# A new order of calls on TensorE, ScalarE, VectorE and GpSimd in a fused attention-cell and feed-forward kernel

## The diff under test

It permutes the calls in the four lists. No call is added or left out, and no function is changed. The diff, cut: the first part of TensorE's list, most of ScalarE's, the head of GpSimd's and the first part of VectorE's. What is left out are permutations by a few places of the same kind.

```diff
--- before.py
+++ after.py
@@ -590,69 +590,69 @@
             gate(1)
             turn_qk(2)
             turn_qk(3)
+            gate(2)
+            gate(3)
             turn_qk(4)
-            gate(2)
+            score(0, 0)
             turn_qk(5)
-            gate(3)
+            score(0, 1)
             turn_qk(6)
-            score(0, 0)
-            score(0, 1)
             gate(4)
             turn_qk(7)
             gate(5)
             gate(6)
             exponents(0, 0)
             exponents(0, 1)
+            gate(7)
             turn_floor(0)
-            gate(7)
             exponents(1, 0)
+            score(1, 0)
+            values(0)
             exponents(1, 1)
-            values(0)
-            score(1, 0)
+            exponents(2, 0)
             score(1, 1)
-            exponents(2, 0)
             exponents(2, 1)
             score(2, 0)
+            values(1)
+            total_weights()
             score(2, 1)
             exponents(3, 0)
-            values(1)
+            score(3, 0)
             exponents(3, 1)
-            score(3, 0)
-            score(3, 1)
             values(2)
             exponents(4, 0)
             exponents(4, 1)
-            total_weights()
+            score(3, 1)
+            score(4, 0)
+            turn_floor(1)
             values(3)
+            score(4, 1)
             exponents(5, 0)
-            exponents(5, 1)
-            score(4, 0)
-            score(4, 1)
-            turn_floor(1)
-            exponents(6, 0)
             turn_weights(0, 0)
             score(5, 0)
+            turn_weights(0, 1)
+            exponents(5, 1)
+            values(4)
             score(5, 1)
-            turn_weights(0, 1)
-            values(4)
...
@@ -908,150 +908,150 @@
 
                 act.activation(act_scratch[:], half_neg[:, 0:1], ACT.Silu)
 
+            clear_heads()
             load_gates()
+            fill_rows()
             act.preload_act_table_set("natural_log_exp_and_others")
-            clear_heads()
-            fill_keys()
-            fill_rows()
             place_gate_weights()
             copy_qk(0)
             copy_qk(1)
+            fill_keys()
             copy_qk(2)
+            copy_qk(3)
             spread_heads(0)
-            copy_qk(3)
+            log_sigmoid(0)
             copy_qk(4)
+            copy_qk(5)
+            sum_weights(0)
+            copy_qk(6)
+            floor_of(0)
+            copy_qk(7)
             spread_heads(1)
-            log_sigmoid(0)
-            copy_qk(5)
-            copy_qk(6)
-            spread_heads(2)
-            copy_qk(7)
-            spread_heads(3)
-            floor_of(0)
-            spread_heads(4)
             decays(0, 0)
             decays(0, 1)
             log_sigmoid(1)
             decays(1, 0)
+            spread_heads(2)
+            sum_weights(1)
             decays(1, 1)
-            sum_weights(0)
-            sum_weights(1)
             sum_weights(2)
             decays(2, 0)
             decays(2, 1)
+            spread_heads(3)
+            spread_heads(4)
+            floor_of(1)
             spread_heads(5)
             decays(3, 0)
+            decays(3, 1)
+            round_weights(0)
+            decays(4, 0)
             spread_heads(6)
-            decays(3, 1)
-            floor_of(1)
-            spread_heads(7)
-            decays(4, 0)
-            decays(4, 1)
-            round_weights(0)
-            decays(5, 0)
-            decays(5, 1)
-            round_weights(1)
-            copy_weights(0, 0)
-            decays(6, 0)
             norm_mid(0)
             norm_mid(1)
+            decays(4, 1)
+            round_weights(1)
+            decays(5, 0)
+            load_silu()
+            quantise_mid(0)
+            copy_weights(0, 0)
+            decays(5, 1)
+            quantise_mid(1)
             copy_weights(0, 1)
+            high(0)
             copy_weights(0, 2)
+            decays(6, 0)
+            spread_heads(7)
             copy_weights(0, 3)
-            quantise_mid(0)
-            quantise_mid(1)
-            copy_weights(1, 0)
-            high(0)
-            high(1)
             norm_mid(2)
             norm_mid(3)
+            high(1)
+            copy_weights(1, 0)
             copy_weights(1, 1)
+            decays(6, 1)
+            quantise_mid(2)
             copy_weights(1, 2)
-            decays(6, 1)
+            quantise_mid(3)
             copy_weights(1, 3)
-            quantise_mid(2)
-            quantise_mid(3)
-            decays(7, 0)
             high(2)
             high(3)
             copy_xt(0)
             copy_xt(1)
-            decays(7, 1)
+            decays(7, 0)
             copy_xt(2)
             copy_xt(3)
-            load_silu()
+            decays(7, 1)
             norm_mid(4)
             norm_mid(5)
             middle_tap(0, 0)
             middle_tap(0, 1)
-            middle_tap(0, 2)
             right_part(0, 1)
             quantise_mid(4)
             quantise_mid(5)
+            middle_tap(0, 2)
+            high(4)
             middle_tap(0, 3)
-            high(4)
             right_part(0, 3)
             high(5)
             middle_tap(0, 4)
             copy_xt(4)
             middle_tap(0, 5)
             right_part(0, 5)
+            copy_xt(5)
             middle_tap(0, 6)
-            copy_xt(5)
             silu(0, 0)
+            silu(1, 0)
             middle_tap(0, 7)
             middle_tap(1, 0)
-            silu(1, 0)
             silu(2, 0)
             middle_tap(1, 1)
+            right_part(1, 1)
...
@@ -1159,45 +1159,45 @@
                                    ALU.add).then_inc(pool_quantised, 1)
 
             first_constants()
+            more_constants()
             clear_heads()
-            more_constants()
             gate_weights()
             rstd_x(0)
+            rstd_x(1)
             copy_vals(0)
-            copy_vals(1)
-            rstd_x(1)
             finish_cell(0)
             finish_cell(1)
+            copy_vals(1)
+            rstd_mid(0)
             finish_cell(2)
-            rstd_mid(0)
             finish_cell(3)
+            low(0)
             rstd_mid(1)
-            low(0)
+            finish_cell(4)
             low(1)
-            finish_cell(4)
...
@@ -1461,8 +1461,8 @@
                 dve.scalar_tensor_tensor(out=mid[:, n, :], in0=out_bank[n], scalar=out4[:, n:n + 1], in1=mid[:, n, :],
                                          op0=ALU.mult, op1=ALU.add).then_inc(result, 1)
 
+            make_selectors()
             clear()
-            make_selectors()
             stats_x(0)
             norm_x(0)
             norm_x(1)
@@ -1470,123 +1470,122 @@
             norm_x(3)
             stats_x(1)
             norm_x(4)
+            gate_min(0)
             norm_x(5)
+            gate_sums(0)
             norm_x(6)
             norm_x(7)
-            gate_min(0)
-            gate_sums(0)
             gate_max(0)
+            floor_logs(0)
             gate_parts(0)
-            floor_logs(0)
             spread_parts(0, 0)
             spread_parts(0, 1)
-            floor_rows(0)
             weigh(0, 0)
             weigh(0, 1)
             gate_min(1)
             gate_sums(1)
             gate_max(1)
+            weigh(1, 0)
             gate_parts(1)
             row_sum(0)
-            weigh(1, 0)
+            floor_rows(0)
             normaliser(0)
-            weigh(1, 1)
             inverse(0)
             spread_parts(1, 0)
             cell_rows(0)
-            weigh(2, 0)
-            weigh(2, 1)
+            weigh(1, 1)
             cell_stats(0)
             spread_parts(1, 1)
             cell_moments(0)
...
```

More of the change, by code:

```diff
@@ L624, in _ @@
             exponents(4, 1)
-            total_weights()
+            score(3, 1)
+            score(4, 0)
+            turn_floor(1)
             values(3)
+            score(4, 1)
             exponents(5, 0)
-            exponents(5, 1)
-            score(4, 0)
-            score(4, 1)
-            turn_floor(1)
-            exponents(6, 0)
             turn_weights(0, 0)
             score(5, 0)
+            turn_weights(0, 1)
+            exponents(5, 1)
+            values(4)
             score(5, 1)
-            turn_weights(0, 1)
-            values(4)
+            exponents(6, 0)
             turn_weights(0, 2)
+            score(6, 0)
             turn_weights(0, 3)
-            score(6, 0)
+            exponents(6, 1)
+            values(5)
             turn_weights(1, 0)
-            values(5)
             turn_weights(1, 1)
-            turn_weights(1, 2)
-            exponents(6, 1)
-            turn_weights(1, 3)
             score(6, 1)
             exponents(7, 0)
+            turn_weights(1, 2)
+            turn_weights(1, 3)
+            values(6)
             turn_ffn_in(0)
             turn_ffn_in(1)
-            exponents(7, 1)
-            values(6)
+            score(7, 0)
             turn_ffn_in(2)
             turn_ffn_in(3)
-            score(7, 0)
```

(135 more changed lines are left out.)

## What the kernel has to compute

```python
log_f = log_sigmoid(fg); cs = cumsum(log_f, axis=1)      # fg, ig = gates of [q, k, v]
log_D = where(mask, cs[:, :, None] - cs[:, None, :], -inf) + ig[:, None, :]
D_mat = exp(log_D - max(log_D, -1))
C = einsum('hsd,htd->hst', qh, kh) / sqrt(DH) * D_mat
normalizer = maximum(abs(C.sum(-1)), exp(-max_log_D))
h = einsum('hst,htd->hsd', C / (normalizer + EPS), vh)
x = x + (h - mu) / sqrt(var + LN_EPS) * ln_scale         # mu, var over the 256 features
h = bit_linear(layernorm(x), w1)                         # 256 -> 1024
h = silu(depthwise_conv1d(h, conv_w, conv_b))            # 3 taps along the tokens
x = x + bit_linear(h, w2)                                # 1024 -> 256
```

## Baseline

| | before |
|---|---|
| time, median of 2 runs | 117.05 us (116.75 to 117.34) |
| time of the profiled execution | 116.27 us |
| span of the profiled core | 114.5 us (cores 113.4 to 114.5) |
| TensorE matmul busy | 101.6 us (89%) |
| ScalarE busy | 95.7 us (84%) |
| VectorE busy | 90.2 us (79%) |
| GpSimd busy | 54.1 us (47%) |
| granted TensorE clock | 0.997 to 1.0 on all cores |
| chain of waits by engine | TensorE 35%, VectorE 32%, ScalarE 14%, DMA 6%, GpSimd 5%, issue 5% |

### One profiled run, no edit

How to read it: one execution, slowest core, us unless ns; L and a number is a source line. 1 busy time by engine, 2 the same in 40 slices (tenths; PEclk the granted TensorE clock), 3 DMA queues, 4 the chain that set the end, 5 groups by cost and what they waited for, 6 DMA issues and landing times.

```text
span 114.5 us, 2147 instructions; the slowest of 8 cores (113.4 to 114.5 us)
## 1 busy us (share of the span) xinstructions
PE 101.6 (89%) x693; PEld 74.6 (65%) x693; DVE 90.2 (79%) x242; ACT 95.7 (84%) x185; POOL 54.1 (47%) x97
## 2 busy tenths in 40 slices
PE   0985989996999999999999999898878899998990
PEld 0984966744837687458967465265556687997880
DVE  1515943863999988998999899999999999998141
ACT  0895299999999998984999998799999999996540
POOL 7807940000000776976987613566144938540600
PEclk9999999999999999999999999999999999999999
DMA  1979996000000000000000000000000000011222
GB/s 22 238 202 346 292 288 151 1 4 3 3 1 3 4 7 0 0 3 0 0 0 0 6 3 0 0 0 0 6 0 0 0 3 0 6 43 48 92 93 96
DMA packets 7187, 5.62 MB, mean 49 GB/s; under 512 B 2680, under 2 KB 6904, under 8 KB 7176
## 3 DMA queue, kind: packets, MB, share of 16 engines
q1 hardware_dynamic: 7072, 5.43, 16.5%
q10 hardware_dynamic: 104, 0.05, 0.4%
HBM read 4.39 MB, written 1.05 MB: 48 GB/s over the span
## 4 chain that ended last, share of the span: by engine, by line
PE 35%; DVE 32%; ACT 14%; DMA 6%; POOL 5%; issue 5%; ACTq 1%; DVEq 0%; POOLq 0%
ACT q_heads L793 7%; PE score L479 6%; DMA hid<-in_fgate_w 6%; PE bank L493 6%; DVE hid L1423 6%; PE bank L564 5%; DVE hid L1430 3%; PE bank L581 3%; ACT qk L760 3%; DVE mx L1437 3%; DVE cmat L1315 3%; DVE xn L1412 2%; PE hidden L527 2%; PE bank L403 2%; DVE mx L1396 2%
## 5 line engine op out<-in xcount | busy, mean ns | idle before, releaser
L493 PEld LDWEIGHTS bank<-vals,cmat 128*128 128x128 f32 x128 | 15.3, 192 | 1.3 <-issue 0.5
L1103 POOL TENSOR_SCALAR ve<-mv 128x1 f32<-128x1 f32 (+2 forms) x14 | 3.0, 217 | 26.9 <-DVE mv L1359 23.5
L479 PE MATMUL score<-q_heads,qk 128*128 128x512 f32 x32 | 15.6, 603 | 0.0
L493 PE MATMUL bank<-vals,cmat 128*128 128x33 f32 x128 | 15.2, 273 | 0.0
L793 ACT ACTIVATE q_heads<-qk 32x256 f32<-32x256 f32 x32 | 13.2, 412 | 0.4
L527 PE MATMUL hidden<-xt,w1t 128*128 128x256 f16 (+1 forms) x64 | 11.5, 312 | 1.8 <-DVE hid L1430 1.1
L1158 POOL TENSOR_SCALAR tok<-tok,q 128x1024 f32<-128x1024 f32 x8 | 8.9, 1121 | 8.4 <-DVE q L1448 8.4
L1315 DVE SCALAR_TENSOR_TENSOR cmat<-score,decay 128x512 f32<-128x512 f32 x16 | 10.8, 683 | 2.1 <-ACT decay L844 1.8
L1104 POOL TENSOR_TENSOR rs<-ve,half_neg 128x1 f32<-128x1 f32 (+2 forms) x14 | 11.7, 834 | 1.2
L1153 POOL TENSOR_TENSOR hid<-hid,right 128x254 f32<-128x254 f32 (+1 forms) x9 | 7.2, 803 | 10.0 <-DVE hid L1423 10.0
L903 ACT ACTIVATE hq<-bank 128x512 f16<-128x512 f32 x16 | 9.3, 612 | 3.1 <-PE bank L564 3.0
(11 more groups left out here) (154 smaller groups left out, 258.7 us busy)
## 6 DMA issues: line engine op xcount, KB each, us to landing
x_in<-in_x SPq DMA_DIRECT2D x2, 512.0 KB, 8.6
ctx_rows<-in_ctx SPq DMA_DIRECT2D x2, 512.0 KB, 9.6
hid<-in_w SPq DMA_DIRECT2D x1, 1024.0 KB, 14.0
hid<-in_w SPq DMA_DIRECT2D x2, 512.0 KB, 11.9
out<-mid SPq DMA_DIRECT2D x2, 256.0 KB, 2.1
out<-mid SPq DMA_DIRECT2D x4, 128.0 KB, 1.9
keys<-parts SPq DMA_DIRECT2D x18, 2.0 KB
ln_row<-in_ln_scale SPq DMA_DIRECT2D x1, 128.0 KB, 8.3
```

The lines of the kernel that those rows point to most:

```text
L479: pe.matmul(b_score[:, c, :], qk[:, i, KC + c, :], q_heads[:, i % RING, c].rearrange("p r s -> p (r s)"), start=True, stop=True).then_inc( ...
L493: mm = pe.matmul(b_cell[:, CELL * h:CELL * (h + 1)], cmat[:, i % 2, h // HALF, h % HALF, :], vals[:, i, h, :], start=True, stop=True)
```

## Timing with the edit

New time over old: 1.0331, so slower.

The new order is slower. It took 120.33 us (median of 11 runs, 119.88 to 121.74) against 116.38 us of the kernel before, timed beside it (median of 10, 115.97 to 117.34). The ratio is 1.0331, with a 95% interval of 1.0299 to 1.0362. Runs in which one die was slower as a whole count in the medians, but in no ratio and in no average over cores. The profiled core spans 118.1 us instead of 114.5, and the eight cores lie between 116.3 and 118.1 instead of 113.4 and 114.5.

The account below looks back on a forecast made before the run. VectorE's chain of waits was taken to bound 44 to about 89 us, with ScalarE as full in the last stage before the tail. Sum: 117.05 - 3 + 3 + 1.5 + 0.7, giving 119.2 us; range 116.0 to 122.0.

Parts of the forecast that it names:

- The planned gain: Ahead of ScalarE's first decay: three head spreadings leave its queue, some 2 us saved; smaller waits may give 1 us more.
- The late gate weights: At the start: gate loads issued behind the clearing of the heads, the second near 5.7 us, land about 3 us later.
- The table loads: Dummy Silu ahead of the last five decays: two more table loads, 2.6 us of ScalarE, costing 1.5 us.
- waits that the plan did not foresee: No single place named: 0.7 us more, since a late start leaves such waits.
- The way to the other side: Small loads land in 3 us on their own queue, idle ScalarE swallows both table loads: near 115.5 us.

## Afterwards

### Why the prediction was right, and what it missed

The main cause of the measured outcome is one call: ScalarE clears the heads ahead of issuing the loads of the gate weights. With this call alone put back, the new order took 114.12 us instead of 120.33, and the old order with this call alone moved took 122.36 instead of 116.57 beside it. The gate weights come late, which costs a core 3.3 us on average, and TensorE, idle meanwhile, runs its next products at half the clock, which costs about 1.9 us more.

**The direction and the time.** 119.2 us was predicted, with 116.0 to 122.0 as the range and "slower by over 2%" as the likeliest; 120.33 was measured. The sum came close, but of its terms one was a good estimate (3 us gained), one was too large (1.5 us for table loads, 0.1 measured in the time) and one only half of what it should have been (3 us for late gate weights, 6.2 measured). That it was off by only 1.1 us is in part luck: what it added, 3 + 1.5 + 0.7 = 5.2, stands against 6.2 + 0.1 = 6.3, because the surplus of two terms stood in for most of what the third lacked.

**The planned gain, 3 us: right.** It was read from ScalarE's queue, out of which three head spreadings leave ahead of the first decay (the Exp on the exponents of the first sequences), for some 2 us, with 1 us more for smaller waits. With the gate loads put back the first decay starts at 23.1 to 23.6 us instead of 25.9 to 27.1, 3.1 us earlier on the average of the cores (23.29 for 26.42). On the slowest core of the kernel before, ScalarE's longest wait between the gate weights and that decay was 2.21 us; with the gate loads put back it is 1.13 on the same core. With the dummy Silu put back as well, the average span of the eight profiled cores falls from 113.9 to 111.6 us, and the time by 2.2% or 2.6 us. So some of what was won at the first decay is lost again behind it.

**The late gate weights, 3 us: mis-sized, 6.2 us measured.** The path was right: late issue, GpSimd, TensorE's first work, then everything. Three things in it were off. First, the issue. I put the second load near 5.7 us, behind the end of the clearing. The queue did not wait for that: the first gate load was issued at 2.93, 0.01 us after the clearing began, and the second at 3.53. What set the moment was the clearing's own wait for the identity matrices, which GpSimd makes. Second, the landing. It took 8.0 us (3.53 to 11.52), longer than the 7.1 us that I took as the upper end. The two errors cancel: 11.52 is 3.00 us behind the 8.52 of the kernel before, as predicted. But 8.52 was the latest of the eight cores: on the other seven cores of the kernel before, GpSimd began between 5.26 and 7.93, and on six of them TensorE went from its warming products to its first work at 7.64 to 9.16 without a wait. Most cores had no such wait before and got the whole of it.

Third, and by far the largest miss, the clock. TensorE waited 3.69 us, the granted clock read 0.50 from 12 to 18 us (1.2 instead of 2.4 GHz), and its gate products took 3.68 us instead of 1.93. I had no term for it, although the kernel before runs 14 warming products that serve nothing else. With 22 warming products instead of 14 and the loads still late, cores that kept the full clock spanned 115.2 us on average and cores that did not 117.0, while the cores of the new order with early loads span 111.9: 3.3 us for the lateness, which is the predicted term, and about 1.9 us for the clock, which was left out. That is 5.2 of the 6.2 us. The full change averages 117.3 us a core, 5.4 above 111.9, because most of its cores read a lower clock (117.6 us at 0.966 to 0.971, 116.5 at 0.98 to 0.985). And its cores scatter more: the slowest, which gives the time, is 1.1 us above the average instead of 0.4. The Trainium skill states the two levels and that an idle array goes back to the lower one (TensorE: Matmul & The Clock Gate, "Part 1: The HAM clock gate"); the trace agrees, with 0.50 behind 3.69 us of waiting and 1.00 behind a wait of 1.40 us in the kernel before.

**The table loads, 1.5 us: too large, 0.7 to 1.0 us in a core and 0.1 us in the time.** The dummy Silu, which loads the Silu table ahead of its first use, moved ahead of the last five decays. Its loads came where predicted: a load at 52.69 for the dummy Silu, one at 55.09 for the next decay, one at 79.98 ahead of the first real Silu, two more than before. A third extra load, at 0.72, was not foreseen; it is over while ScalarE still waits for the identities. With the dummy Silu alone put back the kernel took 120.59 us, no less than with the loads, although its cores were 0.8 to 1.0 us shorter at like clock. With the gate loads put back as well it took 114.01 against 114.12, and cores at full clock were 0.7 us shorter. In both cases some cores take this back: with the Silu behind the last decay TensorE waits 1.10 to 1.12 us at the start of the feed-forward part, and behind that wait the clock of some cores falls (8 products in 2.73 us on one core, in 1.89 on another). Behind the load at 79.98 VectorE waits 0.90 us for ScalarE's tap. The other two stand near where ScalarE had idle time before (1.58 and 0.42 us around 51 to 53 us); that this is why they cost so little was not tried. The Trainium skill says that functions of one table set should be run together, since each switch to another costs 1.28 us of load and 1.38 us of drain (ScalarE: Activation LUTs, "What ACT_TABLE_LOAD costs" and "Table sets: the hidden batching unit"). The switches and the 1.28 us agree with the trace. The drain is not seen here: the load at 55.09 starts 0.01 us behind the end of the copy before it, and the decay starts 0.01 us behind its end.

**The 0.7 us for "waits that the plan did not foresee"** had no row behind it. It happened to stand in for part of the clock's term, which is luck.

**The way to the other side,** small loads that land in 3 us, did not occur: GpSimd's copy of the gate weights starts at 10.84 to 11.66 on the eight cores, at least 7 us behind the issue at 3.53 (recorded on the slowest core). The gain that it counted on is real, and shows once the loads are early.

### What to carry to other kernels

When a plan moves calls on an engine that also issues loads, look first at which loads now stand behind which waits: a load that costs the engine 0.3 us of issue decided 6 us here, more than twice what all the other moves gained (2.6 us). A wait that TensorE gains is to be priced twice, once for itself and once for the products behind it at half clock. Warming work of the right length avoids the second price: with the loads early, cutting it from 14 to 6 products cost 2.5 us. And a call that switches ScalarE's tables is not free to move across calls that need the other set, though what it costs has to be read from the stage in which each load lands.

### What the runs showed that was not expected

- A DMA issue on ScalarE's queue does not wait for the end of the instruction ahead of it: issued at 2.93 us, with the clearing running from 2.92 to 4.83. (It did wait for what the clearing waited for, the identities at 2.88.)
- A late issue of 2.2 us (3.53 for 1.36) made the gate weights up to 6 us later: on core 7 with early issue GpSimd began at 5.68, with late issue at 11.52. The DMA engines moved 324 to 359 GB/s at that time; whether the small load stood behind the large ones was not tried on its own.
- With 22 warming products and late loads, the three cores that waited 1.53 to 1.64 us kept the full clock and the five that waited 1.93 to 3.23 us lost it. But with the gate loads and the dummy Silu both put back, all eight cores waited 1.10 or 1.11 us at the start of the feed-forward part, and four of them lost it. What decides it beside the wait was not isolated.
- Putting the dummy Silu back behind the last decay saved two table loads and opened that wait of TensorE. In the profiled runs no core had the wait, or lost its clock there, while the Silu stood early.
- With 6 warming products four cores ran their gate products in 2.75 to 3.68 us, against 1.93 at full rate, under a granted clock that the profile gives as 1.00. They had not come up to speed: already the first four products behind the warming took 0.60 or 0.61 us, against 0.41 or 0.42 on the four cores whose clock is seen to fall later. Until the first rise the column reads 1.00, and only the durations tell.
- A late start is not made good: on the slowest core of the full change, 6.37 us at the first decay were 6.5 us at the end.
